# VectorE's order on the last two tiles of an output stage, and the experts' second products one step earlier, in a decoder layer on one core

## The chip, the core and the metric

The kernel runs on one core of a Trainium2 chip. A core has five engines that run their own instruction streams and meet only at semaphores: TensorE (PE; its weight loads are listed apart as PEld), VectorE (DVE), ScalarE (ACT), GpSimd (POOL) and SyncE (SP, which here only issues DMAs). Sixteen DMA engines move data between the core's memory and HBM. The metric is the device time of one execution in microseconds, less is better.

## The reference

The layer is a decoder block in float32 on x of 16 x 112 tokens of width 512 (1792 tokens): a latent self-attention, a cross-attention to a context of 375 tokens per batch, and a routed feed-forward, each behind a layer norm and added to its input. The last part is the one that is touched:

```python
logits = jnp.einsum('bsh,eh->bse', x, classifier_w)        # 12 choices
probs = jax.nn.softmax(logits, axis=-1)
_, idx = jax.lax.top_k(probs + e_score_correction_bias, 2)
rw = jnp.take_along_axis(probs, idx, axis=-1) * 1.5
w_full = jnp.sum(one_hot(idx, 12) * rw[..., None], axis=-2)
act = silu(x @ gate_w[e].T) * (x @ up_w[e].T)               # 8 experts, inner width 256
out = sum_e w_full[e] * (act @ down_w[e].T) + x * sum(w_full[8:])
```

Choices 8 to 11 are no experts: their weight keeps x itself.

## The kernel before

Six stages run one after another, with a barrier of all engines between them. The change touches the last two.

**The second output stage** (`cross_output`; its tiles are named `out_...` in the profile, as those of the first output stage are) takes 14 tiles of 128 tokens. For tile t, TensorE projects the attention's output (`project`, 48 matmuls into `ps_y`, made one tile ahead of the rest). VectorE adds the residual and takes the layer norm's statistics (lines 1865, 153, 156), GpSimd makes the inverse root of the variance (166, 168), and VectorE scales the row to `yn` (160): that is `norm`. TensorE transposes `yn` (`turn`, 1974), ScalarE and VectorE split it into a high and a low part (1818; 1872 is VectorE's `turn`), and TensorE multiplies it by the classifier (`route`, 12 small matmuls into `ps_r`). `route` of VectorE then follows one tile behind: the maximum of the logits (1881), ScalarE's exp (1822), the probabilities, the two best choices (1887 to 1890), their one-hot rows (1892), their sum `chosen` (1894), the weights (1895 to 1898), and last `acc` = y plus the kept share of x (1900). Two small matmuls of TensorE (`count`, 1993 and 1994) count how many tokens of the tile chose each expert before this one and in all. `locate` of VectorE, two tiles behind, turns the counts into places in the experts' lists (1911 to 1919); its last instruction writes `dest_i`. GpSimd scatters the two choices of each token with two indirect DMAs per tile (1774, `scatter`), one queue of semaphores per choice: a scatter waits for the landing of the one before on its own queue. SyncE stores the normed rows and `acc` (1698, 1712). After the last tile VectorE plans the slots: which expert and which list each of 35 slots takes (`plan.make`, 1552 to 1566). The stage's barrier opens when every engine is done, GpSimd's last two scatters landed among them.

VectorE's order in the loop is `norm(t)`, `route(t-1)`, `turn(t)`, `locate(t-2)`; after the loop stand `route(13)`, `locate(12)`, `locate(13)` and the plan. TensorE's order for tile t is two quarters of `project(t+1)` twice, with `turn(t)` between, then `count(t-1)` and `route(t)`; on the last tile `count(13)` follows. `count(t)` waits for `r_done`, which the `acc` instruction raises, and for `locate(t-1)`.

**The experts** (`experts`, tiles `ffn_...`) take 35 units of up to 128 tokens of one expert. SyncE reads the lists of a unit, one unit after the other, and behind list 5 it also loads the last two experts' weights (1587). VectorE merges the two lists (2876, 2877), five units ahead, in its step order `gate(i)`, `merge(i+5)`. GpSimd gathers the rows (2719). For unit i TensorE transposes the rows (`turn_x`, 2765), makes the gate and up products (`project`, 2782, 8 matmul records), transposes the gated rows (`turn`, 2791) and makes the second products (`project_down`, 2800, 4 matmul records). ScalarE copies the transposes (2828), makes the sigmoid (2834), copies the transposed gated rows to `aT` (2840) and scales the result to `yt` (2850). VectorE multiplies twice (2884, 2887). GpSimd adds `yt` into the result rows in HBM with an accumulating indirect DMA (2735); each such add waits for the landing of the one before. `yt` has four buffers. When the last add has landed, SyncE copies the result to the output (2703).

In step i TensorE runs `turn_x(i+1)`, `project(i)`, `turn(i-1)`, `project_down(i-2)`. `run_units` writes out the first two steps and those from 30 on, and loops over the rest. `project` and `project_down` both call `expert`, which loads the expert's number into a register for the address of the weights and waits for the weights.

Of the kernel before, what the change touches and what calls it, by code (L numbers as in the profile page):

```python
# [20 lines left out]
KD = D // P  # L21
# [7 lines left out]
TT = T // P  # L29
# [1560 lines left out]
def cross_output(nc, oT, ahead_of, res, router, keep):  # L1590
# [4 lines left out]
    with ctx:  # L1595
# [259 lines left out]
        @block.vector  # L1855
        def _(dve):
            added.open(dve)

            def norm(t, h, par):
                wait(dve, r_loaded[par], h)  # L1860
                wait(dve, used, t, NQ - 1)
                wait(dve, y_put[par], h, -1)
                if not (isinstance(t, int) and t < 2):
                    wait(dve, r_done, t, -2)
                dve.tensor_tensor(y[par][:, :], ps_y[par][:, :], r_in[par][:, :], ALU.add).then_inc(added.sem, 1)
                wait(dve, added, t)
                wait(dve, turned, t, -2)
                layer.vector(dve, t, yn[par][:, :], y[par][:, :]).then_inc(normed.sem, 1)

            def turn(t, h, par):  # L1870
                wait(dve, hi, t)
                dve.tensor_tensor(xl[par][:, :, :], ps_x[par][:, :, :], xh[par][:, :, :], ALU.subtract).then_inc(lo.sem, 1)

            def route(t, h, par):
                m, total, inv, back = (small[:, i:i + 1] for i in range(4))

                def then(n, ins):
                    ins.then_inc(r_step.sem, 1)
                    wait(dve, r_step, t, n)
                wait(dve, logits, t)  # L1880
                then(0, dve.tensor_reduce(m, ps_r[:, :], AX.X, ALU.max, negate=True))
                wait(dve, r_exp, t)
                then(1, dve.reciprocal(inv, total))
                then(2, dve.tensor_scalar(prob[:, :], prob[:, :], inv, None, ALU.mult))
                then(3, dve.tensor_tensor(biased[:, :], prob[:, :], bias[:, :], ALU.add))
                carry(dve, t, ticks)
                then(4, dve.max(best[:, :], biased[:, :]))
                carry(dve, t, ticks)
                then(5, dve.max_index(best_i[:, :], best[:, :], biased[:, :]))
                then(6, dve.tensor_copy(best_f[:, :], best_i[:, :]))  # L1890
                for c in range(2):
                    ins = dve.tensor_scalar(hot[:, c, :], iota[:, :], best_f[:, c:c + 1], None, ALU.is_equal)
                then(7, ins)
                then(8, dve.tensor_tensor(chosen[:, :], hot[:, 0, :], hot[:, 1, :], ALU.add))
                dve.tensor_tensor(oh[:, bass.ds(t, 1), :], hot[:, :, :].rearrange('p c e -> p (c e)').unsqueeze(1), hot[:, :, :].rearrange('p c e -> p (c e)').unsqueeze(1), ALU.mult)
                then(9, dve.scalar_tensor_tensor(share[:, :], chosen[:, :], ROUTE_SCALE, prob[:, :], ALU.mult, ALU.mult))
                dve.tensor_scalar(weight[:, bass.ds(t, 1), :], share[:, :].unsqueeze(1), 1.0, None, ALU.mult)
                then(10, dve.tensor_reduce(back, share[:, E:TOTAL], AX.X, ALU.add))
                wait(dve, acc_put[par], h, -1 - par)
                dve.scalar_tensor_tensor(acc[par][:, :], yn[par][:, :], back, y[par][:, :], ALU.mult, ALU.add).then_inc(r_done.sem, 1)  # L1900

            def locate(t, par):

                def then(n, ins):
                    ins.then_inc(p_step.sem, 1)
                    wait(dve, p_step, t, n)
                wait(dve, counted, t)
                if not isinstance(t, int) or t > 1:
                    for c in range(2):
                        wait(dve, scattered[c], t, -2)  # L1910
                then(0, dve.tensor_tensor(place[:, t, :], ps_c[:, 0, :], run[:, :], ALU.add))
                dve.tensor_tensor(run[:, :], ps_c[:, 1, :], run[:, :], ALU.add)
                dve.tensor_scalar(entry[par][:, :, 0], ids_f[:, bass.ds(t, 1)].broadcast_to((P, 2)), 0.0, None, ALU.add)
                dve.tensor_tensor(portions[:, :, :], oh[:, t, :].rearrange('p (c e) -> p c e', c=2), over_heads(weight[:, t, :], 2), ALU.mult)
                then(1, dve.tensor_tensor(spot[:, 0:E], place[:, t, :], base[:, 0:E], ALU.add))
                dve.tensor_reduce(entry[par][:, :, 1].bitcast(F32), portions[:, :, :], AX.X, ALU.add)
                then(2, dve.tensor_tensor(spots[:, :, :], oh[:, t, :].rearrange('p (c e) -> p c e', c=2), over_heads(spot[:, :], 2), ALU.mult))
                then(3, dve.tensor_reduce(dest[:, :], spots[:, :, :], AX.X, ALU.add))
                then(4, dve.tensor_copy(dest_i[par][:, :], dest[:, :]))

            def body(t, h, par):
                norm(t, h, par)
                if not (isinstance(t, int) and t == 0):
                    route(t - 1, h, 1 - par)
                turn(t, h, par)
                if not (isinstance(t, int) and t < 2):
                    locate(t - 2, par)
            for h in range(READY, H):
                dve.wait_ge(w_hi_ready, h - READY + 1)
                dve.tensor_tensor(w_lo[:, h, :], w_raw[:, h, :], w_hi[h], ALU.subtract).then_inc(w_lo_ready, 1)  # L1930
            dve.wait_ge(zeroed, 2)
            dve.tensor_scalar(fill_i[:, :], fill_i[:, :], P - 1, None, ALU.bitwise_and).then_inc(zeroed, 1)
            dve.wait_ge(zeroed, 3)
            dve.tensor_scalar(fill[:, :, 0], fill_i[:, :], float(T), None, ALU.add).then_inc(zeroed, 1)
            dve.wait_ge(r_src, 32)
            dve.wait_ge(id_ready, 4)
            dve.wait_ge(tables_ready, 7)
            dve.memset(run[:, :], 0.0).then_inc(tables_ready, 1)
            dve.tensor_copy(spot[:, :], base[:, :]).then_inc(tables_ready, 1)
            dve.wait_ge(tables_ready, 9)  # L1940
            for t in range(4):
                body(t, t // 2, t % 2)
            with dve.Fori(2, TT // 2) as h:
                body(h * 2, h, 0)
                body(h * 2 + 1, h, 1)
            route(TT - 1, TT // 2, 1)
            locate(TT - 2, 0)
            locate(TT - 1, 1)
            plan.make(dve)

        @block.tensor
        def _(pe):
# [24 lines left out]
            def route(t, par):  # L1977
                wait(pe, lo, t)
                if isinstance(t, int) and t == 0:
                    pe.wait_ge(r_split, 2)  # L1980
                else:
                    wait(pe, r_done, t, -1)
                for k in range(KD):
                    mm = mm3(pe, ps_r[:, :], xh[par][:, k, :], xl[par][:, k, :], cls_hi[:, k, :], cls_lo[:, k, :], k == 0, k == KD - 1)
                mm.then_inc(logits.sem, 1)

            def count(t):
                wait(pe, r_done, t)
                if isinstance(t, int) and t == 0:
                    pe.wait_ge(tables_ready, 7)  # L1990
                else:
# [628 lines left out]
def experts(nc, run, rows_n, rows_x, tokens, slots, experts_w, out):  # L2620
# [10 lines left out]
    with ctx:  # L2631
# [45 lines left out]
        def run_units(eng, step):  # L2677


            step(0, 0)  # L2680
            step(0, 1)
            with eng.Fori(0, LOOPS) as h:
                for i in range(2, 6):
                    step(h, i)
            for i in range(4 * LOOPS + 2, NU + 2):
                step(0, i)

        def has(h, i):
# [64 lines left out]
        def _(pe):  # L2753
# [19 lines left out]
                pe.sem_inc(ticks, 1)  # L2773
                return raw[:, bass.ds(e, 1), :].rearrange("p o w -> p (o w)")

            def project(h, i):
                n = h * 4 + i
                w = expert(h, i)
                wait(pe, x_kept, n)
                wait(pe, gated, n, -2)  # L2780
                for k in range(KD):
                    mm = pe.matmul(ps_g[i % 2][:, :], xT[i % 2][:, k, :], w[:, k * 2 * INTER:(k + 1) * 2 * INTER],  # L2782
                                   start=(k == 0), stop=(k == KD - 1))
                mm.then_inc(gu.sem, 1)

            def turn(h, i):
                n = h * 4 + i
# [14 lines left out]
                mm.then_inc(down_mm.sem, 1)  # L2802

            def step(h, i):
                if has(h, i + 1):
                    turn_x(h, i + 1)
                if has(h, i):
                    project(h, i)
                if has(h, i - 1):
                    turn(h, i - 1)  # L2810
                if has(h, i - 2):
                    project_down(h, i - 2)

            turn_x(0, 0)
            run_units(pe, step)
# [2 lines left out]
        def _(act):  # L2818
# [33 lines left out]
            def step(h, i):  # L2852
                if has(h, i + 1):
                    turn_x(h, i + 1)
                if has(h, i):
                    sigmoids(h, i)
                if has(h, i - 1):
                    keep(h, i - 1)
                if has(h, i - 2):
                    copy_y(h, i - 2)  # L2860

            turn_x(0, 0)
            run_units(act, step)
# [138 lines left out]
```

## Time and profile before

| | before |
|---|---|
| median of 3 runs | 2281.41 us (2280.91 to 2284.15) |
| the profiled execution's own time | 2280.95 us |
| its span, first to last instruction | 2279.2 us |
| mean granted clock of TensorE | 0.964 |
| busy share: PE / PEld / DVE / ACT / POOL | 92 / 74 / 61 / 42 / 38 % |
| DMA moved, mean rate | 230.23 MB, 101 GB/s |

Times in rows are microseconds from the start of the span; a mean in a group of instructions is in nanoseconds. PEclk is the share of full speed that TensorE's clock was granted; 0.50 is the lower of two levels. What stands in brackets behind an instruction of the timeline is how long its engine was idle before it and what ended that. The y of unit n is written by the nth copy of line 2850, the add of unit n is the nth DMA of line 2735, counted from 0.

### The profile page before, as it was taken

How to read it: one execution, taken by the hardware profiler on the slowest of the kernel's cores; microseconds unless marked ns; L12 is line 12 of the kernel's file. 1: busy time of each engine (PE TensorE's matmuls, PEld its weight loads, DVE VectorE, ACT ScalarE, POOL GpSimd, SP SyncE). 2: the span in 40 equal slices, each digit the busy share in tenths (PEclk: the TensorE clock that was granted, in tenths of full speed). 3: DMA queues.
4: the chain of work that ended last, by engine and by line, in shares of the span. 5: the costliest groups of instructions: out<-in, count | busy, mean ns of one | idle time of the engine just before them, and what ended most of it. 6: DMA issues, size and time to landing. Idle time of an engine off the chain costs nothing. (4 is left out here: it accounts for less than half of the span.)

```text
span 2279.2 us, 36906 instructions
## 1 busy us (share of the span) xinstructions
PE 2100.5 (92%) x10838; PEld 1693.3 (74%) x10839; DVE 1380.0 (61%) x3046; ACT 946.2 (42%) x2030; POOL 868.6 (38%) x977
## 2 busy tenths in 40 slices
PE   6899999987899997799999999999999799949994
PEld 6788888875777776588888888888887588824442
DVE  6455555557888886477677777777777556631110
ACT  4233333334232322365665665666565422213331
POOL 5100000002666666444433433443443256524552
PEclk9999999998999998899999999999999899969997
DMA  8212121146444444242222222222221284425555
GB/s 242 73 54 74 56 71 57 54 126 189 142 149 137 143 150 150 93 132 73 64 72 76 63 70 65 63 65 70 63 64 41 67 262 146 142 82 112 90 90 110
DMA packets 290938, 230.23 MB, mean 101 GB/s; under 512 B 150194, under 2 KB 257314, under 8 KB 288482
## 3 DMA queue, kind: packets, MB, share of 16 engines
q1 hardware_dynamic: 277122, 194.39, 29.0%
q0 software_dynamic: 8736, 18.39, 4.7%
q10 hardware_dynamic: 4992, 16.37, 2.2%
q8 instruction: 45, 0.74, 0.1%
q14 instruction: 43, 0.35, 0.1%
HBM read 140.30 MB, written 92.46 MB: 102 GB/s over the span
## 5 line engine op out<-in xcount | busy, mean ns | idle before, releaser
L2434 ACT ACTIVATE ca_prob<-ca_ps_s,ca_down,ca_scales 112x487 f32<-112x487 f32 x256 | 194.0, 758 | 243.2 <-DVE ca_down L2562 243.2
L2243 POOL TENSOR_TENSOR ca_k<-ca_k 125x512 f32<-125x512 f32 x64 | 83.1, 1298 | 326.1 <-DVE ca_k L2525 326.1
L2558 DVE TENSOR_REDUCE ca_top<-ca_ps_s 112x1 f32<-112x487 f32 x256 | 168.4, 658 | 42.6 <-PE ca_ps_s L77 42.6
L76 PE MATMUL out_ps_y<-out_w_lo,out_o_hi 128*128 128x512 f32 x448 | 178.6, 399 | 0.0
L645 POOL COPY sa_val<-lat_v 112x128 f32<-112x128 f32 (+1 forms) x64 | 19.6, 308 | 411.6 <-PE sa_ps_o L704 411.3
L75 PE MATMUL ca_ps_p<-ca_w_hi,ca_c_hi 128*125 128x512 f32 x384 | 157.2, 409 | 14.6 <-DVE ca_w_lo L2579 10.0
L75 PE MATMUL out_ps_y<-out_w_hi,out_o_hi 128*128 128x512 f32 x308 | 128.6, 418 | 37.9 <-DVE out_o_lo L1300 17.1
L2552 DVE TENSOR_TENSOR ca_pT_lo<-ca_ps_t,ca_pT_hi 125x448 fp32r<-125x448 f32 x256 | 152.7, 616 | 3.0 <-ACT ca_pT_hi L2442 3.0
L77 PE MATMUL ca_ps_p<-ca_w_hi,ca_c_lo 128*125 128x512 f32 x384 | 152.9, 398 | 0.0
L76 PE MATMUL ca_ps_p<-ca_w_lo,ca_c_hi 128*125 128x512 f32 x384 | 152.8, 398 | 0.0
L2333 PEld LDWEIGHTS ca_ps_t<-ca_ident,ca_prob 112*125 112x125 f32 x1024 | 132.3, 189 | 19.1 <-ACT ca_prob L2434 11.3
L2442 ACT ACTIVATE ca_pT_hi<-ca_ps_t 125x448 fp32r<-125x448 f32 x256 | 125.7, 545 | 48.7 <-PE ca_ps_t L2333 48.6
L2333 PE MATMUL ca_ps_t<-ca_ident,ca_prob 112*125 112x112 f32 x1024 | 133.8, 273 | 8.5 <-ACT ca_prob L2434 8.5
L2782 PE MATMUL ffn_ps_g<-expert_raw,ffn_xT 128*128 x280 | 127.5, 598 | 0.2 <-issue 0.2
L77 PE MATMUL out_ps_y<-out_w_hi,out_o_lo 128*128 128x512 f32 x308 | 123.5, 401 | 0.0
L75 PE MATMUL sa_ps_q<-x0T_hi,qf_hi 128*128 128x448 f32 (+1 forms) x256 | 111.0, 434 | 6.4 <-DMA sa_xl<-x0T_lo 6.4
L2245 POOL TENSOR_TENSOR ca_k_rstd<-ca_ssum,ca_minus_half 125x4 f32<-125x4 f32 x64 | 65.3, 1020 | 128.5 <-DVE ca_ssum L2535 128.1
L75 PE MATMUL ca_ps_s<-ca_kT_hi,ca_q_hi 128*112 128x488 f32 x256 | 108.5, 424 | 3.3 <-POOL ca_q_lo L2234 2.4
L1173 POOL TENSOR_TENSOR out_q<-out_q 128x512 f32<-128x512 f32 x56 | 72.0, 1286 | 90.7 <-DVE out_q L1332 90.7
L2884 DVE TENSOR_TENSOR ffn_sig<-ffn_ps_g,ffn_sig 128x256 f32<-128x256 f32 x35 | 14.9, 425 | 145.7 <-ACT ffn_sig L2834 145.7
L75 PE MATMUL ca_ps_o<-ca_pT_hi,ca_v_hi 125*128 125x448 f32 (+1 forms) x256 | 99.8, 390 | 0.9 <-DVE ca_pT_lo L2552 0.9
L75 PEld LDWEIGHTS out_ps_y<-out_w_hi,out_o_hi 128*128 128x128 f32 x308 | 59.6, 194 | 54.5 <-issue 22.6
(299 smaller groups left out, 6074.1 us busy)
## 6 DMA issues: line engine op xcount, KB each, us to landing
self_outT<-sa_ov SPq DMA_DIRECT2D x64, 224.0 KB, 2.4
out_o_raw<-self_outT SPq DMA_DIRECT2D x56, 256.0 KB, 2.9
cross_qT<-out_qt SPq DMA_DIRECT2D x56, 256.0 KB, 2.4
ca_q_raw<-cross_qT SPq DMA_DIRECT2D x64, 224.0 KB, 2.8
cross_outT<-ca_ov SPq DMA_DIRECT2D x64, 224.0 KB, 3.0
out_o_raw<-cross_outT SPq DMA_DIRECT2D x56, 256.0 KB, 4.1
expert_raw<-in_expert_w SPq DMA_DIRECT2D x8, 1536.0 KB
ca_c_first<-in_ctxT SPq DMA_DIRECT2D x15, 750.0 KB, 5.2
```

The lines of the kernel that those rows point to most:

```text
L75: pe.matmul(out, a_hi, b_hi, start=start, stop=False)
L76: pe.matmul(out, a_hi, b_lo, start=False, stop=False)
L77: return pe.matmul(out, a_lo, b_hi, start=False, stop=stop)
L1173: pool.tensor_tensor(a, a, b, ALU.add).then_inc(q_added.sem, 1)
L2243: pool.tensor_tensor(k1[0:m, :], k1[0:m, :], k2[0:m, :], ALU.add).then_inc(k_added.sem, 1)
L2245: pool.tensor_tensor(k_rstd[0:m, :], ssum[0:m, :], minus_half[0:m, :], ALU.pow).then_inc(k_scaled.sem, 1)
L2333: mm = pe.transpose(ps_t[j % 2][0:CT, t, :], prob[j % 2][:, t * CT:(t + 1) * CT], ident[0:S, 0:S])
L2434: act.activation(prob[j % 2][:, 0:KV], ps_s[j % 2][:, 0:KV], ACT.Exp, bias=down[:, j:j + 1], scale=scales[par][:, n:n + 1], accum_out=tota ...
L2442: act.activation(pT_hi[0:CT, :, j, :], ps_t[j % 2][0:CT, :, :], ACT.Copy).then_inc(pT_hi_ready.sem, 1)
L2552: dve.tensor_tensor(pT_lo[0:CT, :, j, :], ps_t[j % 2][0:CT, :, :], pT_hi[0:CT, :, j, :], ALU.subtract).then_inc(pT_ready.sem, 1)
L2558: dve.tensor_reduce(top[:, j:j + 1], ps_s[j % 2][:, 0:KV], AX.X, ALU.max, negate=True).then_inc(topped.sem, 1)
L2782: mm = pe.matmul(ps_g[i % 2][:, :], xT[i % 2][:, k, :], w[:, k * 2 * INTER:(k + 1) * 2 * INTER], start=(k == 0), stop=(k == KD - 1))
```

## The change

In the output stage, `norm` is cut into `add` (residual and statistics) and `scale`, and `route` into `rank` (up to the two best choices), `choose` (one-hot rows and weights) and `keep_x` (`acc`). In the loop they run in the order of before. VectorE's loop ends one pair of tiles earlier, and the last two tiles are written out in another order: `locate(11)` stands between `add(13)` and `scale(13)`, `turn(13)` between `rank(12)` and `choose(12)`, `locate(12)` ahead of `keep_x(12)` and of all of tile 13's route, and `locate(13)` ahead of `keep_x(13)`. TensorE's `route(t)` waits for the exp of the tile before instead of its `acc`, and `count(t)` for `chosen` (step 8 of the route) instead of `acc`.

In the experts, `project(i)` is cut into two halves with `turn(i-1)` between them, and `project_down(i-1)` follows in the same step, where `project_down(i-2)` stood. ScalarE copies `aT` of i-1 ahead of the sigmoid of i and `yt` of i-1 behind it. There is one step less, and in the first step `turn_x(1)` stands behind the first half of `project(0)`.

```diff
-            def norm(t, h, par):
+            def add(t, h, par):
...
                 wait(dve, added, t)
+                layer.statistics(dve, t, y[par][:, :])
+
+            def scale(t, par):
                 wait(dve, turned, t, -2)
-                layer.vector(dve, t, yn[par][:, :], y[par][:, :]).then_inc(normed.sem, 1)
+                layer.scale(dve, t, yn[par][:, :], y[par][:, :]).then_inc(normed.sem, 1)
...
             def body(t, h, par):
-                norm(t, h, par)
+                add(t, h, par)
+                scale(t, par)
                 if not (isinstance(t, int) and t == 0):
-                    route(t - 1, h, 1 - par)
+                    rank(t - 1)
+                    choose(t - 1)
+                    keep_x(t - 1, h, 1 - par)
                 turn(t, h, par)
...
-            with dve.Fori(2, TT // 2) as h:
+            with dve.Fori(2, TT // 2 - 1) as h:
                 body(h * 2, h, 0)
                 body(h * 2 + 1, h, 1)
-            route(TT - 1, TT // 2, 1)
-            locate(TT - 2, 0)
-            locate(TT - 1, 1)
+            h, t = TT // 2 - 1, TT - 1
+            body(t - 1, h, 0)
+            add(t, h, 1)
+            locate(t - 2, 1)
+            scale(t, 1)
+            rank(t - 1)
+            turn(t, h, 1)
+            choose(t - 1)
+            locate(t - 1, 0)
+            keep_x(t - 1, h, 0)
+            rank(t)
+            choose(t)
+            locate(t, 1)
+            keep_x(t, h + 1, 1)
             plan.make(dve)
...
-                    wait(pe, r_done, t, -1)
+                    wait(pe, r_exp, t, -1)
...
             def count(t):
-                wait(pe, r_done, t)
+                wait(pe, r_step, t, 8)
...
-            for i in range(4 * LOOPS + 2, NU + 2):
+            for i in range(4 * LOOPS + 2, NU + 1):
                 step(0, i)
...
             def step(h, i):
-                if has(h, i + 1):
+                n, start = h * 4 + i, isinstance(h, int) and i == 0
+                if has(h, i + 1) and not start:
                     turn_x(h, i + 1)
                 if has(h, i):
-                    project(h, i)
+                    w = expert(h, i)
+                    wait(pe, x_kept, n)
+                    wait(pe, gated, n, -2)
+                    project(i, w, range(KD // 2))
+                if start:
+                    turn_x(h, i + 1)
                 if has(h, i - 1):
                     turn(h, i - 1)
-                if has(h, i - 2):
-                    project_down(h, i - 2)
+                if has(h, i):
+                    project(i, w, range(KD // 2, KD))
+                if has(h, i - 1):
+                    project_down(h, i - 1)
...
                 if has(h, i + 1):
                     turn_x(h, i + 1)
+                if has(h, i - 1):
+                    keep(h, i - 1)
                 if has(h, i):
                     sigmoids(h, i)
                 if has(h, i - 1):
-                    keep(h, i - 1)
-                if has(h, i - 2):
-                    copy_y(h, i - 2)
+                    copy_y(h, i - 1)
```

## Rows read from the trace of the kernel before

**Rows 1.** Busy by stretch: length; PE, PEld, DVE, ACT, POOL (instructions); PEclk; DMA.

```profile
1970.00:1990.00 20.00, 20.00 (x106) 16.85 (x105) 12.07 (x45) 4.37 (x10) 12.74 (x13) 1.00 0.48 158
2006.70:2010.30 3.60, 3.55 (x16) 3.46 (x16) 0.00 (x1) 0.00 (x0) 1.92 (x2) 0.50 0.01 1
2062.00:2217.00 155.00, 154.22 (x473) 75.31 (x473) 30.44 (x110) 50.51 (x132) 78.12 (x105) 0.99 0.53 87
2062.80:2066.20 3.40, 3.35 (x4) 1.41 (x5) 1.12 (x4) 0.00 (x0) 0.00 (x0) 0.53 0.30 78
2066.20:2072.00 5.80, 5.80 (x19) 2.84 (x18) 1.43 (x6) 1.92 (x5) 3.01 (x4) 1.00 0.33 33
```

**Rows 2.** The chain of waits at the experts' end: start, length, what.

```profile
2217.66 0.70 ACT ffn_yt L2850
...
2219.35 6.05 DMA x<-ffn_yt,ffn_spot_i
```

**Rows 3.** Timeline of GpSimd at the experts' end: start, length, instruction.

```profile
2226.33 1.60 POOL L2735 DMA_INDIRECT x<-ffn_yt,ffn_spot_i  x1 [3.70 <-DMA x<-ffn_yt,ffn_spot_i]
...
2260.65 1.56 POOL L2735 DMA_INDIRECT x<-ffn_yt,ffn_spot_i  x1 [3.99 <-DMA x<-ffn_yt,ffn_spot_i]
```

**Rows 4.** Timeline of GpSimd from the output stage's last tiles into the experts.

```profile
1999.94 1.35 POOL L1774 DMA_INDIRECT tokens_of_experts<-out_entry,out_dest_i  x1 [0.19 <-issue]
2006.84 0.96 POOL L1774 DMA_INDIRECT tokens_of_experts<-out_entry,out_dest_i  x1 [5.55 <-DVE out_dest_i L1919]
...
2015.77 0.96 POOL L1774 DMA_INDIRECT tokens_of_experts<-out_entry,out_dest_i  x1 [6.70 <-DVE out_dest_i L1919]
...
2020.37 1.06 POOL L1774 DMA_INDIRECT tokens_of_experts<-out_entry,out_dest_i  x1 [2.37 <-DMA tokens_of_experts<-out_entry,out_dest_i]
2021.73 0.96 POOL L1774 DMA_INDIRECT tokens_of_experts<-out_entry,out_dest_i  x1 [0.30 <-issue]
2027.24 0.21 POOL L131 MEMSET ffn_ident<- 128x128 f32 x1 [4.56 <-POOLq L1595]
```

**Rows 5.** Timeline of VectorE on the output stage's last two tiles and the plan.

```profile
1999.79 0.55 DVE L160 TENSOR_SCALAR out_yn<-out_y,out_mean_var 128x512 f32<-128x512 f32 x1 [1.01 <-POOL out_mean_var L168]
...
2004.61 0.68 DVE L1872 TENSOR_TENSOR out_xl<-out_ps_x,out_xh 128x512 fp32r<-128x512 f32 x1
...
2010.30 0.17 DVE L1881 TENSOR_REDUCE out_small<-out_ps_r 128x1 f32<-128x12 f32 x1 [3.73 <-PE out_ps_r L77]
...
2012.13 0.17 DVE L1890 CAST out_best_f<-out_best_i 128x8 f32<-128x8 uint32 x1
...
2012.74 0.17 DVE L1894 TENSOR_TENSOR out_chosen<-out_hot 128x12 f32<-128x12 f32 x1
...
2016.72 0.17 DVE L1911 TENSOR_TENSOR out_choice_place<-out_ps_c,tokens_of_expert 128x8 f32<-128x8 f32 x1 [1.23 <-PE out_ps_c L1994]
...
2018.14 0.18 DVE L1552 CAST out_slot<-out_slot_i 128x36 f32<-128x36 int32 x1
...
2023.03 0.18 DVE L1566 CAST slot_list<-out_where 128x36 int32<-128x36 f32 x1
```

**Rows 6.** Timeline of VectorE in the output stage's tile loop.

```profile
1962.42 1.01 DVE L1890 CAST out_best_f<-out_best_i 128x8 f32<-128x8 uint32 x1
```

**Rows 7.** Timeline at the end of TensorE's stall early in the experts.

```profile
2060.49 0.16 DVE L2876 TENSOR_TENSOR ffn_list_i<-ffn_listed 128x1 int32<-128x1 int32 x1 [10.91 <-DMA ffn_listed<-tokens_of_experts]
...
2061.63 0.44 PE L2791 MATMUL ffn_ps_a<-ffn_ident,ffn_a 128*128 128x128 f32 x2 [3.49 <-DVE ffn_a L2887]
...
2062.85 1.22 PE L2800 MATMUL ffn_ps_y<-expert_raw,ffn_aT 128*128 x1 [0.78 <-ACT ffn_aT L2840]
```

**Rows 8.** Timeline of one step in the experts' loop.

```profile
2192.11 0.38 PE L2791 MATMUL ffn_ps_a<-ffn_ident,ffn_a 128*128 128x128 f32 x2
...
2192.33 1.02 PE L2800 MATMUL ffn_ps_y<-expert_raw,ffn_aT 128*128 x2
...
2192.59 0.38 ACT L2840 ACTIVATE ffn_aT<-ffn_ps_a 128x256 f32<-128x256 f32 x1
```

More of the change, by code:

```diff
@@ L1872, in turn, with rank @@
                 dve.tensor_tensor(xl[par][:, :, :], ps_x[par][:, :, :], xh[par][:, :, :], ALU.subtract).then_inc(lo.sem, 1)
-            def route(t, h, par):
-                m, total, inv, back = (small[:, i:i + 1] for i in range(4))
+            m, total, inv, back = (small[:, i:i + 1] for i in range(4))
+            def rank(t):
                 def then(n, ins):
@@ L1889, in route, with choose, then @@
                 then(5, dve.max_index(best_i[:, :], best[:, :], biased[:, :]))
+            def choose(t):
+                def then(n, ins):
+                    ins.then_inc(r_step.sem, 1)
+                    wait(dve, r_step, t, n)
                 then(6, dve.tensor_copy(best_f[:, :], best_i[:, :]))
@@ L1898, in route, with keep_x @@
                 then(10, dve.tensor_reduce(back, share[:, E:TOTAL], AX.X, ALU.add))
+            def keep_x(t, h, par):
                 wait(dve, acc_put[par], h, -1 - par)
@@ L2774, in expert, with project @@
                 return raw[:, bass.ds(e, 1), :].rearrange("p o w -> p (o w)")
[L2776 to L2781, printed above, removed]
+            def project(i, w, ks):
+                for k in ks:
                     mm = pe.matmul(ps_g[i % 2][:, :], xT[i % 2][:, k, :], w[:, k * 2 * INTER:(k + 1) * 2 * INTER],
                                    start=(k == 0), stop=(k == KD - 1))
-                mm.then_inc(gu.sem, 1)
+                if k == KD - 1:
+                    mm.then_inc(gu.sem, 1)
             def turn(h, i):
```

## The prediction

> **What bounds the kernel now.** The change touches two places, so I read these two stages and their seam, in the order in which the time is lost. First the busy time by stretch [rows 1]: inside the output stage's tile loop TensorE is busy 20.00 of 20 us, and inside the experts 154.22 of 155 us at granted clock 0.99. In both loops TensorE sets the pace, and a shorter wait of another engine is worth nothing there. What is left lies at the ends of the loops, where few engines work.
>
> End of the experts: the accumulating DMAs ("adds") of the y tiles into the result go out one at a time, each behind the landing of the one before. The chain of waits [rows 2] leaves the engines at the y copy of 2217.66 and the add of 2219.35 (unit 27), the last that follows its y at once. The next comes 6.98 us later, and from 2226.33 to the last at 2260.65 [rows 3] there are six gaps, 34.32 / 6 = 5.72 us each: a chain of DMAs ends the stage.
>
> End of the output stage: the scatters into the lists [rows 4]. Tile 12's first goes at 2015.77, tile 13's first waits for its landing (2020.37, a step of 4.60), tile 13's second goes 1.36 later, at 2021.73, and GpSimd starts the experts at 2027.24, 5.51 us after that last issue, having waited at the stage's closing barrier. Why is tile 12's pair so late? On VectorE [rows 5] route(13) begins at 2010.30, locate(12) comes behind all of it, ahead of locate(13) at 2016.72, then the slot plan from 2018.14 to 2023.21 (5.07 us). The chain alternates VectorE and TensorE: locate(11) ends at 2006.57, 3.73 us idle for count(12) and the classifier of 13, route(13), locate(12), 1.23 us idle for count(13), locate(13). Much of it waits for work that is ready: tile 12's counts need only `chosen`.
>
> **Part 1, VectorE's order on the last two tiles.** No arithmetic is added, so I lay the same durations in the new order, on the clock of before. Pieces [rows 5]: locate 1.42 (2016.72 to 2018.14), rank 1.83 (2010.30 to 2012.13), choose up to `chosen` 0.78 (2012.13 to 2012.74 + 0.17) and then four more small instructions, xl 0.68, keep_x, an instruction over as many elements, about 0.7.
> - Statistics of 13 end at 1998.78 as before (1999.79 less its idle 1.01). locate(11) now fills the wait for GpSimd's root: to 2000.20. scale(13) starts there, 0.41 later than its 1999.79; 0.55 later rank(12) begins, at 2000.75, and ends at 2002.58; turn(13) to 2003.26; `chosen`(12) at 2004.04, and choose is over well before the next wait ends.
> - TensorE counts tile 12 on `chosen`. By the idle times above locate(12) starts 1.23 later, 2005.27, and ends at 2006.69; keep_x(12) to 2007.4; logits of 13 are there 3.73 after `chosen`, at 2007.77.
> - rank(13) and choose(13): `chosen` after 2.61, at 2010.38; locate(13) 1.23 later, 2011.61 to 2013.03.
> - Scatters: 0.27 behind the end of locate (2006.57 to 2006.84), the second 1.36 behind the first: 2013.30 and 2014.66. Each queue also waits for its own previous landing: from the issue at 1999.94 three steps of 4.60 give 2013.74, which is earlier, so this does not bind (with the 1.35 us issue of that first one it is 2014.1).
> - 2021.73 - 2014.66 = 7.1 us. The slot plan now ends at 2013.03 + 0.7 + 5.07 = 2018.8; the scatter's landing opens the next stage at 2014.66 + 5.51 = 2020.17, so the plan stays hidden with over a microsecond to spare; without that cover every later microsecond of it counts.
>
> Bounds: the TensorE bursts above ran at granted clock 0.50 [rows 1], 3.55 us busy; at the full clock half of each goes, and the queue's 2013.74 is then the floor: 2021.73 - 2013.74 = 8.0 us. At the lower end, small stalls of VectorE beside scatters, 6.5. I keep 7.1, since the gaps of TensorE ahead of these bursts stay between 2 and 4 us and the 3.49 us gap in the experts [rows 7] was followed by the low clock.
>
> The DMAs that move: the store of tile 13's normed rows leaves 0.4 later, tile 12's residual store behind locate(12) instead of ahead of it, both on SyncE's queue, which has nothing else to send until the next stage; tile 13's residual store a little earlier. The loop of VectorE loses its last pair to written-out code: its seam falls into body(12), ahead of a wait for TensorE. The two weaker waits of TensorE (exp in place of the whole route, `chosen` in place of it) act in every tile, but are worth nothing where it is never idle.
>
> **A rule weighed.** VectorE now works beside six scatter issues of GpSimd. In the tile loop, while GpSimd computes a product, a cast of VectorE took 1.01 [rows 6], where the same cast takes 0.17 in the tail [rows 5]: 0.84 lost. The Trainium skill ("GPSIMD Engine Reference", section "Key points") says that GpSimd shares its SBUF interfaces with VectorE and that two-input instructions and two-port modes contend. By that rule the gain of this part would shrink with every scatter; the rival below prices it without the page. I take next to nothing: a scatter issue ran until 2018.00 (2020.37 less its idle 2.37 [rows 4]), beside locate(13), and none of that stage's small instructions in its 1.42 us shows such a stall.
>
> **Part 2, second products one step behind.** Call P a unit's first products, T its transposes, D its second products. Per step the work is unchanged, 5.80 us [rows 1]. What moves: P is cut in halves around T of the unit before, D is that of the unit before rather than two before, so y(n) comes one step earlier, but that step now holds one D more at its end.
> - The anchor is the stall at the start: gate(2) stands on VectorE behind the merge of list 6, whose DMA lands at 2060.49, so T(2) starts at 2061.63 [rows 7], in both orders. Work in front of the stall is equal: before P0 to P3 and D0, after P0 to P2, half of P3, D0 and D1; half a P is four matmuls, as a D is.
> - Before, after the stall: T(2), 0.78 idle, D(1) at low clock (0.53, 3.40 us), the next step from 2066.2, D(2) done at 2072.0 [rows 1]. After: T(2) to 2062.07, half P3 at low clock 3.40, to 2065.5, D(2) half slow until 2066.2, the rest at full clock (half of 3.40 = 1.70 in all): 2067.5. So y(2), and with equal steps every later y, comes 4.5 us earlier.
> - Every add up to unit 27 follows its y, so it moves with it; from there the chain of 6.98 and six times 5.72 stays as long as it is, and only its start moves. End: 4.5 us earlier. Four buffers let y run four units ahead of the adds, so y is not held up by them.
> - Bounds: 4.1 if the resume gives nothing (5.80 - 1.70), 6.5 if the clock is full from 2062.07. The 6.98 may be 5.8 (1.2 more); I leave it, as it stands where GpSimd's loop ends, which is kept.
>
> Covers: T(i-1) needs the gate of i-1; between P(i-1) and T(i-1) now lie D, the transposes of x and half a P, 3.8 us, while merge and both gate products together took 1.14 [rows 7]. ScalarE's order (aT, sigmoid, y) is that of the new arrivals.
>
> **Sum.** 7.1 + 4.5 = 11.6 us, against the profiled execution's own 2280.95 (span 2279.2 and 1.75 around it): 2269.35. The median of the runs shown is 0.46 higher, within their spread; I say 2269.4.
>
> **Rivals.**
> 1. *The D wait (slower).* D(i-1) now waits for a copy made in the same step. T starts at 2192.11, the copy runs from 2192.59 to 2192.97 [rows 8]; with half a P behind T, D is due 0.22 + 1.70 = 1.92 after T's start, the copy is done after 0.86: 1.06 spare. Behind the stall, though, TensorE idled 0.78 ahead of D while the expert's address was loaded. Were that paid in every step, 33 x 0.78 = 26 us, less 11.6: 2295. It decides from 0.35 us a step. Against it: in the steady loop the load hides, T at 2192.11 is followed by D at 2192.33, and it stands ahead of the wait. 4 in 100.
> 2. *Adds take back part 2.* If adds among gathers need more than 5.8 us, they, not y, set the pace: part 2 is gone at 5.80 + 4.5 / 32 = 5.94 a unit. For it: one gap of 6.98; against: six of 5.72. 2269.4 + 4.5 = 2273.9. 9 in 100.
> 3. *Contention in part 1.* Six scatters at 0.84 lose 5.0: 2274.4. 5 in 100.
> 4. *The barrier is held by something else*, as the slot plan: part 1 is lost, 2276.5. 3 in 100.
> 5. *More*: full clocks and no long add, 8.0 + 6.5 + 1.2 = 15.7, 2265.3; I give the region of 2266 8 in 100.
> 6. *Neither part reaches the end*: 2281.4, 3 in 100.
>
> The forecast keeps 68. The range 2265 to 2274 covers the forecast with its bounds, 2 and 5, and leaves 15 in 100 outside. Faster by over 0.2% (4.6 us, about what a measurement here tells from no change): 68 + 9 + 5 + 3 + 8 = 93; within: 3; slower: 4.
>
> **What would show it.** locate(11) between the statistics and scale(13); route(13) starting about 2.5 us sooner; the last scatter at about 2014.7 and GpSimd's first memset of the experts near 2020. Then T(2) 34.4 us behind that memset, as before (2061.63 - 2027.24); steps of 5.8; last add 4.5 sooner relative to the memset (233.4 before, 228.9 after). Wrong would be: idle TensorE ahead of D, add gaps above 5.8 in the loop, or a memset still at 2025 or later.

## The result, and the profile after

| | before | changed |
|---|---|---|
| median | 2282.57 us (2280.91 to 2285.49, 6 runs) | 2274.32 us (2268.53 to 2276.81, 6 runs) |
| ratio | | 0.9964, interval 0.9950 to 0.9979 |
| profiled execution, its own time (span) | 2280.95 us (2279.2) | 2275.31 us (2273.6) |
| mean granted clock | 0.964 | 0.963 |
| busy share PE / DVE | 92 / 61 % | 92 / 61 % |

The change made the kernel faster by 8.25 us by the medians; 11.6 was forecast, and 2274.32 lies just above the range's upper end of 2274. The same kernel was measured twice more, on other occasions (below): 2270.0 and 2271.38 us, both inside the range, or 11.8 and 10.2 us gained. So two things have to be explained: what is systematically short of the forecast, and what differs from one execution to the next.

I lay both traces out by four marks: tile 13's residual add on VectorE (1996.94 before), GpSimd's first memset of the experts ([rows 4]), the last add of the experts ([rows 3]) and the end of the span.

| stretch | before | changed | change |
|---|---|---|---|
| start to tile 13's residual add | 1996.94 | 1999.20 | +2.26 |
| to the memset | 30.30 | 23.15 | -7.15 |
| to the last add | 233.41 | 231.39 | -2.02 |
| to the end of the span | 18.55 | 19.86 | +1.31 |
| sum (2279.2 to 2273.6) | | | -5.60 |

The first line lies ahead of the new order of the last two tiles; of the change only TensorE's two weaker waits and VectorE's loop, which ends a pair earlier, reach into it. The last is the end of the last add and the final copy. The two in the middle are the change: 7.15 of 7.1 forecast, and 2.02 of 4.5.

**The output stage's tail**, the timeline of VectorE in the changed kernel, to be held against [rows 5] (start, length, line, instruction, in brackets the idle time ahead of it and what ended it):

```profile
1999.20 0.69 DVE L1865 TENSOR_TENSOR out_y<-out_ps_y,out_r_in 128x512 f32<-128x512 f32 x1 [3.20 <-PE out_ps_y L77]
...
2000.76 0.17 DVE L1923 TENSOR_TENSOR out_choice_place<-out_ps_c,tokens_of_expert 128x8 f32<-128x8 f32 x1
...
2002.12 0.55 DVE L160 TENSOR_SCALAR out_yn<-out_y,out_mean_var 128x512 f32<-128x512 f32 x1
2002.58 0.17 DVE L1885 TENSOR_REDUCE out_small<-out_ps_r 128x1 f32<-128x12 f32 x1
...
2005.61 0.17 DVE L1904 TENSOR_TENSOR out_chosen<-out_hot 128x12 f32<-128x12 f32 x1
...
2006.95 0.17 DVE L1923 TENSOR_TENSOR out_choice_place<-out_ps_c,tokens_of_expert 128x8 f32<-128x8 f32 x1 [0.60 <-PE out_ps_c L2020]
...
2009.45 0.17 DVE L1885 TENSOR_REDUCE out_small<-out_ps_r 128x1 f32<-128x12 f32 x1 [0.39 <-PE out_ps_r L77]
...
2013.46 0.17 DVE L1923 TENSOR_TENSOR out_choice_place<-out_ps_c,tokens_of_expert 128x8 f32<-128x8 f32 x1 [0.61 <-PE out_ps_c L2020]
...
2015.48 0.18 DVE L1552 CAST out_slot<-out_slot_i 128x36 f32<-128x36 int32 x1
...
2020.35 0.18 DVE L1566 CAST slot_list<-out_where 128x36 int32<-128x36 f32 x1
```

The reader sees `locate` three times (line 1923): of tile 11 inside the wait that was idle before, of tile 12 ahead of tile 13's route, of tile 13 last. Behind the residual add, VectorE's waits for TensorE have shrunk from 3.73 and 1.23 to between 0.4 and 0.6. GpSimd, to be held against [rows 4]:

```profile
2008.55 1.34 POOL L1774 DMA_INDIRECT tokens_of_experts<-out_entry,out_dest_i  x1 [1.40 <-DVE out_dest_i L1931]
2010.20 0.96 POOL L1774 DMA_INDIRECT tokens_of_experts<-out_entry,out_dest_i  x1 [0.30 <-issue]
2015.06 1.34 POOL L1774 DMA_INDIRECT tokens_of_experts<-out_entry,out_dest_i  x1 [3.90 <-DVE out_dest_i L1931]
2016.70 0.96 POOL L1774 DMA_INDIRECT tokens_of_experts<-out_entry,out_dest_i  x1 [0.30 <-issue]
2022.35 0.20 POOL L131 MEMSET ffn_ident<- 128x128 f32 x1 [4.68 <-POOLq L1595]
```

Tile 13's scatter no longer waits for the landing of tile 12's: `out_dest_i` releases both pairs. From the last issue to the memset it is 5.65 (5.51 before).

**The start of the experts.** The end of TensorE's stall, VectorE's and then TensorE's timeline, to be held against [rows 7]:

```profile
2057.61 0.16 DVE L2907 TENSOR_TENSOR ffn_list_i<-ffn_listed 128x1 int32<-128x1 int32 x1 [13.53 <-DMA ffn_listed<-tokens_of_experts]
...
2058.75 0.69 PE L2814 MATMUL ffn_ps_a<-ffn_ident,ffn_a 128*128 128x128 f32 x2 [6.33 <-DVE ffn_a L2918]
2059.23 3.62 PE L2804 MATMUL ffn_ps_g<-expert_raw,ffn_xT 128*128 x4
2062.65 2.93 PE L2823 MATMUL ffn_ps_y<-expert_raw,ffn_aT 128*128 x4
2065.41 0.60 PE L2791 MATMUL ffn_ps_x<-ffn_ident,ffn_xg 128*128 128x128 f32 x4
```

T(2) stands 36.40 behind the memset, not 34.39, and D(2) is done 6.66 after T(2)'s start, where the forecast had 5.9. Behind it the loop runs as forecast; busy time by stretch (columns as in [rows 1]):

```profile
2058.75:2065.41 6.66, 6.66 (x10) 2.99 (x11) 1.17 (x4) 0.86 (x3) 3.81 (x6) 0.55 0.55 102
2062.00:2212.00 150.00, 150.00 (x463) 73.18 (x462) 28.70 (x104) 52.23 (x129) 76.44 (x104) 0.99 0.56 90
2065.41:2071.22 5.81, 5.81 (x19) 2.84 (x18) 1.38 (x6) 2.03 (x5) 3.00 (x4) 1.00 0.41 61
```

TensorE has no idle time left in the loop, and a step is 5.81. The end, GpSimd's adds of units 28, 29, 30 and 34, to be held against [rows 3]:

```profile
2218.63 1.60 POOL L2761 DMA_INDIRECT x<-ffn_yt,ffn_spot_i  x1 [2.63 <-DMA x<-ffn_yt,ffn_spot_i]
2224.81 1.60 POOL L2761 DMA_INDIRECT x<-ffn_yt,ffn_spot_i  x1 [2.91 <-DMA x<-ffn_yt,ffn_spot_i]
2230.68 1.58 POOL L2761 DMA_INDIRECT x<-ffn_yt,ffn_spot_i  x1 [4.07 <-DMA x<-ffn_yt,ffn_spot_i]
...
2253.74 1.56 POOL L2761 DMA_INDIRECT x<-ffn_yt,ffn_spot_i  x1 [4.02 <-DMA x<-ffn_yt,ffn_spot_i]
```

The long gap of 6.98 is 6.18 now and stands one unit later.

### The profile page after: what moved, and what is told of

The parts are those of the page before. It is cut to its first block and busy times, and to the rows that moved or that the text cites. A ratio compares the mean times of both kernels' runs of the same rounds, so it can differ in the third digit from the quotient of the medians.

```text
span 2273.6 us, 36855 instructions
## 1 busy us (share of the span) xinstructions
PE 2102.7 (92%) x10838; PEld 1694.3 (75%) x10839; DVE 1378.1 (61%) x3046; ACT 948.8 (42%) x2030; POOL 866.3 (38%) x977
## 5 line engine op out<-in xcount | busy, mean ns | idle before, releaser
L2804 PE MATMUL ffn_ps_g<-expert_raw,ffn_xT 128*128 x280 | 136.1, 609 | 0.8 <-ACT ffn_xT L2859 0.8
```

## The experiments

Why does list 6 land later? Its DMA is queued on SyncE directly behind the loads of experts 6 and 7 (two of 1.5 MB). In what follows, places are given as us behind GpSimd's first memset of the experts, each trace from its own. **Theory A**: with D a step earlier, the first add goes out 23.66 behind the memset instead of 28.82, so it runs beside these loads, takes of the transfer engines what they need, and list 6 behind them is late: a cost of the change. **Theory B**: the reading of this list varies from one execution to the next, and the changed kernel's trace has a late one.

The runs came in two groups on a chip each; the first four share runs of the kernel before with a median of 2281.83 (2277.38 to 2288.79, 13 runs), the last four with 2281.53 (2277.44 to 2285.34, 15 runs).

**The changed kernel again** (no edit).

> The changed kernel once more, for a second trace of it. Theory A (the first add of the experts, now issued beside the loads of the last two experts' weights, holds list 6 back): the transposes of unit 2 start about 36.4 us behind GpSimd's first memset of the experts again, and the kernel stays about 8 us faster than before. Theory B (the reading of the lists varies from one execution to the next, and the first trace of the change met a late one): about 34.4 us, and the last add about 229 us behind that memset instead of 231.4.

2270.0 us (2265.31 to 2272.17), ratio 0.9943 (0.9928 to 0.9957). Tile 13's residual add was at 1996.93, as before the change; the memset 23.05 behind it, T(2) 36.16 behind the memset, the last add 229.49. So 2.3 us of the first trace's shortfall lay ahead of the new order of the last tiles, but list 6 was late again: T(2) came as theory A has it, the last add nearly as theory B has it.

**Part 1 alone**: the output stage as changed, the experts as before (the edit is against the changed kernel).

```diff
...
-                    project(i, w, range(KD // 2, KD))
-                if has(h, i - 1):
-                    project_down(h, i - 1)
+                if has(h, i - 2):
+                    project_down(h, i - 2)
...
```

> Only the output stage's edits, the experts as before. Both theories: from the add of tile 13 to the memset of the experts 23.2 us instead of 30.3, so 7.1 us faster than before, and from that memset on the trace of before, the transposes of unit 2 at 34.4 us and the last add at 233.4. A gain under 5 us would mean that the shorter tail is given back elsewhere.

2274.17 us (2270.78 to 2275.57), ratio 0.9963 (0.9949 to 0.9976): 7.7 us. The memset is 22.82 behind tile 13's add, the first add 28.91, T(2) 33.97 and the last add 232.13 behind the memset, 1.3 us ahead of the 233.4 expected.

**Part 2 alone**: the experts as changed, the output stage as before (against the changed kernel too).

```diff
...
-            body(t - 1, h, 0)
-            add(t, h, 1)
-            locate(t - 2, 1)
...
+            route(TT - 1, TT // 2, 1)
+            locate(TT - 2, 0)
+            locate(TT - 1, 1)
...
```

> Only the experts' edits, the output stage as before. Theory A: list 6 is late here too, the transposes of unit 2 at 36.4 us behind the memset, and the kernel about 2 us faster than before. Theory B: 34.4 us, and about 4.5 us faster.

2275.39 us (2271.94 to 2280.16), ratio 0.9975 (0.9963 to 0.9988): 6.4 us. The memset is at 29.63 again; the first add stands 22.75, T(2) 35.69 and the last add 228.61 behind it. The lateness of T(2) belongs to part 2, though it is only 1.3 us here, and the gain is larger than either theory had it. The two parts alone add up to 14.1 us, where the changed kernel of the same group gained 11.8; the intervals of the three are too wide to tell these apart.

**The changed kernel with experts 6 and 7 loaded behind list 12**, so that nothing big stands ahead of list 6.

```diff
-                if s == LEAD:
+                if s == 12:
```

> The changed kernel, with the last two experts' weights loaded behind list 12 instead of list 5. Nothing then stands between lists 5 and 6, so both theories have no stall at unit 2: the 6.3 us gap and the stretch at the low clock behind it go, about 9 us sooner on TensorE. What the adds give back when the weights cross them later is open: one add of some 7 us or more could cost 2 to 4 us, since the chain of adds has only about 0.1 us a unit to catch up. Expected 14 to 18 us faster than before; a stall that only moves to a later unit would leave it where the changed kernel is.

2265.3 us (2264.66 to 2267.9), ratio 0.9930 (0.9917 to 0.9944), 4.7 us less than the changed kernel in the same group and 16.5 less than the kernel before, of 14 to 18 expected: the fastest version here. T(2) is at 29.08, and there is no stall. The loads now cross adds; GpSimd's timeline, the adds of units 3 to 6:

```profile
2061.43 1.59 POOL L2761 DMA_INDIRECT x<-ffn_yt,ffn_spot_i  x1 [2.54 <-DMA x<-ffn_yt,ffn_spot_i]
2067.07 1.58 POOL L2761 DMA_INDIRECT x<-ffn_yt,ffn_spot_i  x1 [1.84 <-DMA x<-ffn_yt,ffn_spot_i]
2076.27 1.60 POOL L2761 DMA_INDIRECT x<-ffn_yt,ffn_spot_i  x1 [5.39 <-PE ffn_ps_x L2791]
2084.20 1.60 POOL L2761 DMA_INDIRECT x<-ffn_yt,ffn_spot_i  x1 [4.12 <-DMA x<-ffn_yt,ffn_spot_i]
```

Two gaps of 9.20 and 7.93 stand where 5.8 is usual. The third line puts its wait down to TensorE, but by the program this add waits only for its y, done at 2070.86, and for the landing of the add before. So adds and loads do slow each other; here the adds pay, there the list. Of the 7.1 us by which T(2) is earlier (36.16 less 29.08), 5.2 reach the last add (229.49 less 224.25).

**The changed kernel a third time** (no edit).

> The changed kernel a third time, beside the next run, which is compared with it. The first two times gave 8.3 and 11.8 us by the medians. If what differs is a drift of executions in stages that the change leaves alone, the places of the change repeat: memset 23.0 to 23.2 us behind the add of tile 13, T(2) 36.1 to 36.4 behind the memset, the last add 229.4 to 231.4 behind it. If list 6 itself reads differently from one execution to the next, T(2) comes anywhere from 34.4 to 36.4.

2271.38 us (2268.39 to 2275.93), ratio 0.9957 (0.9943 to 0.9971). The memset is 23.15 behind tile 13's add, which is at 1999.44, late by 2.5 this time. T(2) is at 35.15 and the last add at 228.19, each about a microsecond earlier than I expected: the list's lateness varies, from 0.8 to 2.0 us against the 34.39 of before.

**The first add held back behind list 6**: GpSimd gathers one unit further ahead, and the gather of unit 6, which needs list 6, stands ahead of the first add.

```diff
-            for s in range(LEAD):
+            for s in range(LEAD + 1):
                 prepare(0, s)
             for i in range(4):
-                prepare(0, i + LEAD)
+                prepare(0, i + LEAD + 1)
                 add(0, i)
...
```

> GpSimd gathers one unit further ahead, so that its first add stands behind the merge of list 6 and can't run beside the loads of experts 6 and 7. Theory A, the early first add (23.6 us behind the memset, 28.8 in the kernel before) is what holds list 6 back: T(2) is at 34.0 to 34.6 again, 1.5 to 2 us earlier than in the changed kernel. The adds then start some 11 us later, at 34 to 35, one each 5.7 us, so the last add can't be before 34.5 + 34 x 5.7 = 228.3, and the time is within 2 us of the changed kernel's in the same batch. Theory B, the list's reading varies whatever the adds do, or the new order of TensorE holds it back: T(2) stays at 36 or later.

2271.74 us (2268.39 to 2272.04), ratio 0.9953 (0.9939 to 0.9966). T(2) is at 34.29, as theory A has it, and with TensorE's order as changed; that is 0.9 us earlier than the third run of the changed kernel (35.15), where 1.5 to 2 were expected, as that run's own lateness was small. Until list 6 has landed, GpSimd's order differs from the changed kernel's in nothing but the missing first add. The chains of waits show the list's own flight; first the kernel before, then the changed kernel, the third run of it, and this one (start, length, what):

```profile
2055.16 5.31 DMA ffn_listed<-tokens_of_experts
```

```profile
2050.22 7.37 DMA ffn_listed<-tokens_of_experts
```

```profile
2050.29 6.28 DMA ffn_listed<-tokens_of_experts
```

```profile
2048.23 5.36 DMA ffn_listed<-tokens_of_experts
```

In all four traces with the early add beside the loads the flight was 6.28 to 7.37 (7.37, 7.15, 6.28, and 7.06 with part 2 alone); in all four in which the first add went out behind the issue of list 6 it was 5.31 to 5.61 (5.31 and 5.61 in the kernel before, 5.36 with part 1 alone, 5.36 here). The issue stood at the same place each time, 27.0 to 27.5 behind the memset. What the transfer engines did, in stretches of 2 us of the changed kernel:

```profile
2046.35:2048.35 2.00, 2.00 (x7) 0.98 (x6) 0.00 (x0) 0.38 (x1) 1.30 (x1) 1.00 0.85 281
2048.35:2050.35 2.00, 2.00 (x8) 0.96 (x7) 0.00 (x0) 0.47 (x2) 0.00 (x0) 1.00 1.07 175
...
2054.35:2056.35 2.00, 0.00 (x0) 0.00 (x0) 0.00 (x0) 0.00 (x0) 0.00 (x0) 0.54 0.19 68
```

and of this kernel, at the same distance from the memset:

```profile
2046.47:2048.47 2.00, 2.00 (x9) 1.14 (x8) 0.00 (x0) 0.61 (x3) 0.00 (x0) 1.00 0.53 94
...
2052.47:2054.47 2.00, 0.00 (x0) 0.00 (x0) 0.82 (x4) 0.00 (x0) 0.29 (x2) 1.00 0.03 6
```

The last two numbers of a row are the share of the DMA engines and the GB/s. Some 26 to 28 us behind the memset, where the second load begins, the changed kernel's engines are full (1.07) while they move 175 GB/s; without the add they are half free (0.53, 94). In the four traces with the early add this stretch shows shares of 0.82 to 1.07 at 141 to 175 GB/s, in the four others 0.53 to 0.63 at 88 to 123. At 32 to 34 the changed kernel still has 68 GB/s under way, and here the list has landed. How the engines share the loads and the add among them isn't shown by these rows, nor why an add a microsecond or two behind the list's issue costs the list nothing. Holding the add back takes the lateness away but gives the time back elsewhere: the adds start at 35.34 and then go at 5.73 each (230.29 less 35.34, over 34), so that the last is at 230.29, and the time is that of the changed kernel in the same group. The second half of theory A's expectation, a time within 2 us, came out too.

**The kernel before with experts 6 and 7 loaded behind list 12.**

```diff
-                if s == LEAD:
+                if s == 12:
```

> The kernel before with experts 6 and 7 loaded behind list 12, so that the start has no stall. Beside the changed kernel with the same late load (2265.3 median, last add 224.25 behind the memset, T(2) 29.1) it prices the two parts without the stall. If y sets the adds, part 2 is worth a step less half a P, 5.80 - 1.70 = 4.1: the last add is at 228.3, and the time is 2265.3 + 7.2 + 4.1 = 2276.6. If the adds, held up by the weights that now cross them, set the pace from there, the order of the second products is worth under 2 us: last add at 224.5 to 226, time 2273 to 2274.5.

2278.46 us (2273.68 to 2286.88, 11 runs), ratio 0.9987 (0.9975 to 0.9998); 2276.6 was expected if y sets the adds. The last add is 230.63 behind the memset, 6.4 later than with the new order (224.25), where 4.1 were expected if y sets the adds and under 2 if the adds' own pace does. D(2) ends 39.14 behind the memset here and 32.73 with the new order, 6.41 apart, of which 4.1 were expected. The missing 2.3 is the lead-in. TensorE's timeline, here:

```profile
2038.41 1.11 PE L2765 MATMUL ffn_ps_x<-ffn_ident,ffn_xg 128*128 128x128 f32 x4 [17.58 <-DMA ffn_xg<-x_normed,ffn_row_i]
2041.32 1.12 PE L2765 MATMUL ffn_ps_x<-ffn_ident,ffn_xg 128*128 128x128 f32 x4 [1.79 <-DMA ffn_xg<-x_normed,ffn_row_i]
2042.65 6.16 PE L2782 MATMUL ffn_ps_g<-expert_raw,ffn_xT 128*128 x8 [0.21 <-issue]
```

and the changed kernel with the late load:

```profile
2026.88 1.12 PE L2791 MATMUL ffn_ps_x<-ffn_ident,ffn_xg 128*128 128x128 f32 x4 [16.32 <-DMA ffn_xg<-x_normed,ffn_row_i]
2028.77 3.71 PE L2804 MATMUL ffn_ps_g<-expert_raw,ffn_xT 128*128 x4 [0.78 <-ACT ffn_xT L2859]
```

The old order waits for the rows of unit 1 before the first products of unit 0 begin, 4.24 after the first transposes; the new one begins 1.89 after them. In the kernels with the stall this lead is swallowed by it.

That the last adds are as far apart as the two D(2)s is chance, though. In this trace TensorE itself idles while the loads cross, for gathered rows and their transposes:

```profile
2082.51 0.66 PE L2765 MATMUL ffn_ps_x<-ffn_ident,ffn_xg 128*128 128x128 f32 x4 [0.56 <-DMA ffn_xg<-x_normed,ffn_row_i]
2083.80 3.70 PE L2782 MATMUL ffn_ps_g<-expert_raw,ffn_xT 128*128 x8 [0.64 <-ACT ffn_xT L2828]
```

Its y 5 comes 7.49 behind y 4, and the adds catch up with their y's: at unit 27 an add goes out 1.0 behind the end of its y's copy. With the new order TensorE never idles there, and the adds stay behind, by 7.6 us at unit 6 and still by 4.8 at unit 28. So with the late load y sets the adds' end in the old order, and in the new order their own pace does; what part 2 alone is worth without the stall can't be read from these two ends.

**The kernel before once more** (no edit), for a second trace.

> The kernel before once more, for a second trace. If the places of the change repeat: memset 30.3 us behind the add of tile 13, T(2) 34.4 behind the memset, a long add gap of 7.0 at unit 28, last add 233.4 behind the memset. If the long gap is chance it stands elsewhere or is missing, and the last add is 1.2 us earlier.

2281.24 us. The memset is 29.54 behind tile 13's add (30.30 in the first trace), T(2) 34.20 behind it, the last add 232.93; the long gap stands at unit 28 again, with 6.69. In all four traces of the old order it is the longest gap from unit 9 on (6.98, 6.69, 6.80 with the late load, 6.03 with part 1 alone). In the three traces of the changed kernel it stands one unit later, with 6.18 to 6.26, and with part 2 alone no gap from unit 9 on is over 5.87. What makes it isn't shown.

## Why the prediction was wrong

- **Part 1, 7.1 us: held.** Measured from tile 13's residual add, the forecast had the memset at 2020.17 less 1996.94, 23.23; the three executions gave 23.15, 23.05 and 23.15, the three other traces with this output stage 22.82 to 23.43. The 30.30 that the forecast started from was the longest of four, though (29.54, 29.63 and 29.84 in the others): by the means of all ten traces part 1 is worth 6.7 us. The steps came in their order and within 0.7 us each: `chosen` of tile 12 forecast 7.10 behind that add, measured 6.41; `locate` of tile 12 8.33 and 7.75; of tile 13 14.67 and 14.26. What was gained there the scatters took back in part: the second stood 1.64 behind the first, not 1.36. The plan stayed hidden (it ends at 2020.53, the memset is at 2022.35), the queue's own landing did not bind, the barrier opened 5.65 behind the last issue (5.51 before), and TensorE took as long for the classifier as at the low clock of before (granted 0.50 from 2005.60 to 2009.45; route(13) starts 3.84 after `chosen` of tile 12, forecast 3.73).
- **Contention with the scatters (rival 3): not at the price feared.** `locate` of tile 12 overlaps the issue of 2006.19 by 0.2 us, that of tile 13 none, and both take 1.32. The rank of tile 13 stands beside the issue of 2010.20 and takes 2.06, of 1.83 forecast: 0.2 us lost, not 0.84. The Trainium skill ("GPSIMD Engine Reference", section "Key points") has GpSimd share its SBUF interfaces with VectorE, with contention for instructions in a two-port mode or with two SBUF inputs. Of that the issues in the tail show these 0.2 us at most. The loop's cast of 1.01 [rows 6] ended at 1963.43, with a product of GpSimd beside it until 1963.40; whether such a cast is of either kind, no run here shows.
- **The step that failed is part 2's anchor**: that T(2) starts at 2061.63, 34.4 behind the memset, "in both orders". It came at 36.40, 36.16 and 35.15. I had read that list 6's landing ends the stall and that it doesn't depend on TensorE's order, but not what the earlier y sets going: the first add, 5.2 us sooner, beside the loads that list 6 is queued behind. The prediction let "every add" move with its y and asked only whether the adds would keep up, never whom they would hinder. With the first add moved away and nothing else changed ahead of the list's landing, T(2) was back at 34.29: shown. The Trainium skill ("DMA: Bandwidth & Descriptors", section "Issuing engines are not separate DMA queues") says that transfers issued by different engines run on the same 16 DMA engines and interleave. The runs agree, with 5.31 to 5.61 us of flight for the list without the early add and 6.28 to 7.37 with it.
- **The resume behind the stall, forecast 5.9 us from T(2) to the end of D(2)**, took 6.66, 5.12 and 5.13. In the first trace D(2) ran at low clock for most of its length, too: 2.93, behind a half of P(3) of 3.62. In the second and third only the half of P(3) did (3.08 and 3.10), and D(2) took 1.88. The length of the idle time ahead doesn't order them: 6.33, 6.12 and 5.58 us in these three, but 6.53 with part 2 alone, where D(2) took 1.88, too. In the first two traces the granted clock had fallen while TensorE still stood idle (0.54 in the stretch 2054.35 to 2056.35, 0.56 in the second from 2051.98 to 2053.98). What made the first trace's resume longer stays open.
- Both terms together, D(2)'s end relative to the memset: forecast 40.3, measured 43.06, 41.28 and 40.28, against 44.80 before: 1.7, 3.5 and 4.5 us gained. In the first trace that is the forecast's 4.5 less 2.0 for the anchor and 0.8 for the resume. The last add moved by 2.0, 3.9 and 5.2. So the gain passes from y to the last add, as forecast; the anchor and the resume set its size, and the shorter long gap adds the rest. One add didn't move with its y: that of unit 1 stands behind the gather of unit 6, and so behind list 6, and went out 9.2 us behind its y in the first trace; the next was back at 0.8, so that it cost nothing at the end. The third run shows the 4.5 by luck: list 0.8 later, resume 0.8 shorter.
- **The D wait (rival 1): refuted.** TensorE is busy 150.00 of 150 us in the loop. **The adds as a bound (rival 2): refuted for this kernel.** From unit 17 to unit 27 each add goes out 1.0 behind the end of its y's copy, with gaps of 5.8 as the y's have. The adds become the bound where they fall behind, as with the first add held back or with the loads crossing them.
- **The long add gap** I kept at 6.98; it was 6.18, 6.26 and 6.18, which gave 0.7 to 0.8 us that the forecast did not count.
- **Executions drift ahead of the change.** Tile 13's residual add came between 1996.15 and 2000.26 in the six traces with the changed output stage, between 1995.44 and 2001.18 in the four with the old one, so that no effect of the change shows ahead of it. The first trace's 2.26 us is of this size: between its marks the changed code gained 9.17. That 2274.32 lies above the range by 0.3 us is therefore partly chance; the late anchor is there in all three runs. What makes executions drift wasn't looked into, and whether it explains the whole distance of the three medians (8.25, 11.8, 10.2) stays open. Their mean is 10.1 us.

## What to carry to other kernels

When work is moved forward, ask of every transfer it triggers what it now runs beside, and who is queued behind that: here an add of one tile, earlier by a step, delayed a list of 1 KB that the next stall hung on. A stall that stays in place swallows gains ahead of it: the lead of 2.3 us that the new order has at the start reached nothing while the stall stood. By the medians the change is worth 13.2 us where the stall is gone (2278.46 to 2265.3, on two occasions and two chips, and with TensorE idling in the old order where the loads cross), against 8 to 12 where it stands. Compare traces from marks next to the change, not by their ends, when the stages ahead drift by microseconds.

## What the runs showed that I had not expected

- Beside two loads of 1.5 MB one accumulating DMA of a tile of 256 KB filled the DMA engines (share 1.07 at 175 GB/s, against 0.53 at 94 without it) and lengthened the flight of a 1 KB list issued 3.8 us after it (2046.01 to 2049.77): 5.31 to 5.61 us in four traces without it, 6.28 to 7.37 in four with it.
- The reverse as well: two such loads crossing the adds stretched two gaps to 9.20 and 7.93 us, and of the delay only a part was made up: the adds were 7.6 us behind their y's at unit 6 and 4.8 at unit 28.
- TensorE's resume at the lower of its two levels (granted 0.50, 1.2 GHz) differs between traces without following the idle time ahead: for the same eight matmuls 3.62 and 2.93 us behind 6.33 of idle time, 3.56 and 1.88 behind 6.53, 3.08 and 1.88 behind 6.12, 3.10 and 1.88 behind 5.58, 3.37 and 2.12 behind 4.59.
